# Weights of v without the ones' columns, the ones written into v's buffer once

## The edit

The v part of the combined weights and of the bias row no longer has the columns that make the ones: 96 columns in both layers instead of 100 (layer 0) and 108 (layer 1). GpSimd fills vA with 1 in the set-up, before the first product is let go. ScalarE's copy out of PSUM reads 96 columns a pair and writes each head's channels, leaving out the column of ones. Everything after vA is as it was.

```diff
-QKVCOLS = tuple(2 * QK[L] + VCOLS[L] for L in (0, 1))
+QKVCOLS = tuple(2 * QK[L] + C for L in (0, 1))
...
-        NZERO_FIRST, NZERO = 3, (6, 12)
+        NZERO_FIRST, NZERO = 4, (7, 14)
...
                     for p in range(PAIRS):
-                        mm = pe.matmul(g[0:PT, p * VCOLS[L]:(p + 1) * VCOLS[L]], xnT[L][:, p * PT:(p + 1) * PT], wqkv[L][:, 2 * QK[L]:QKVCOLS[L]],
+                        mm = pe.matmul(g[0:PT, p * C:(p + 1) * C], xnT[L][:, p * PT:(p + 1) * PT], wqkv[L][:, 2 * QK[L]:QKVCOLS[L]],
                                        start=(p == 0), stop=(p == PAIRS - 1), skip_group_check=True)
...
-                    act.activation(vA[L][:, :, :].rearrange("p a c -> p (a c)"), ps[bank_of[f"v{L}"]][0:PT, 0:PAIRS * VCOLS[L]], ACT.Copy)\
+                    act.activation(free(vA[L][:, 0, 0:1], (HD[L] + 1, PAIRS * NH[L]), (1, HD[L])),
+                                   free(ps[bank_of[f"v{L}"]][0:PT, 0:1], (HD[L], PAIRS * NH[L]), (1, HD[L])), ACT.Copy)\
                        .then_inc(s_ve[L], 1)
...
-            fills = {L: ((xnT[L][C:C + 1, :], 1.0), (xqT_high[L][C:C + 1, :].bitcast(f32), 1.0), (xqT_low[L][C:C + 1, :].bitcast(f32), 0.0),
+            fills = {L: ((xnT[L][C:C + 1, :], 1.0), (xqT_high[L][C:C + 1, :].bitcast(f32), 1.0), (xqT_low[L][C:C + 1, :].bitcast(f32), 0.0), (vA[L][:, :, :], 1.0),
                          (kM[L][:, :, :], 0.0), (vM[L][:, :, :, :, :], 0.0), (oT[L][C:C + 1, :], 1.0)) for L in (0, 1)}
...
                 pool.wait_ge(s_xn["A0"], 2)
-                fill(1, 0, 6)
+                fill(1, 0, 7)
                 last_column(1)
...
-            fill(0, NZERO_FIRST, 6)
+            fill(0, NZERO_FIRST, 7)
...
-    values = np.full(weights.shape[:-1] + (2, NH[L] // 2, HD[L] + 1), ones, np.float32)
-    values[..., :HD[L]] = np.moveaxis(v.reshape(v.shape[:-1] + (NH[L] // 2, 2, HD[L])), -2, -3)
-    out[..., 2 * QK[L]:] = values.reshape(values.shape[:-3] + (VCOLS[L],))
+    out[..., 2 * QK[L]:] = np.moveaxis(v.reshape(v.shape[:-1] + (NH[L] // 2, 2, HD[L])), -2, -3).reshape(v.shape)
```

More of the change, by code:

```diff
@@ L1361, in _qk_columns, with _qkv @@
     return rows
-def _qkv(weights, L, ones):
+def _qkv(weights, L):
     q, k, v = weights[..., :C], weights[..., C:2 * C], weights[..., 2 * C:]
@@ L1389, in host_arrays @@
         a[f"par96_{L}"] = np.concatenate(
-            [col(get("g1")), col(get("b1")), col(get("g2")), col(get("b2")), _qkv(get("qkv_w"), L, 0), get("w1")], 1)
+            [col(get("g1")), col(get("b1")), col(get("g2")), col(get("b2")), _qkv(get("qkv_w"), L), get("w1")], 1)
         chunks = lambda v: v.reshape(HCH, 128).T
@@ L1394, in host_arrays @@
             norm3 + [chunks(get("c1")), get("w2").reshape(HCH, 128, C).transpose(1, 0, 2).reshape(128, -1), np.zeros((128, PAD), np.float32)], 1)
-        a[f"rows{L}"] = _qkv(get("qkv_b"), L, 1)[None]
+        a[f"rows{L}"] = _qkv(get("qkv_b"), L)[None]
         a[f"cols{L}"] = np.tile(get("c2")[None], (PT, 1))
```

## The program it belongs to

```python
def layer(x):
    h = windows(roll(_ln(x, g1, b1)))                 # 49 tokens each
    q, k, v = split(h @ qkv_w + qkv_b)                # per head
    attn = einsum('wqhd,wkhd->whqk', q * scale, k) + rel_bias + mask
    attn = softmax(attn, axis=-1)
    o = einsum('whqk,wkhd->wqhd', attn, v)
    x = x + unroll(o @ proj_w + proj_b)
    m = gelu(_ln(x, g2, b2) @ fc1_w + fc1_b)
    m = _ln(m, g3, b3)                                # layer 0 only
    return x + m @ fc2_w + fc2_b
```

## Baseline

| | before |
|---|---|
| time, median of 3 (range) | 853.1 us (851.85 to 854.17) |
| time of the profiled execution | 853.57 us |
| its span on the slowest core | 851.8 us |
| TensorE busy | 837.7 us, 98% |
| VectorE busy | 676.9 us, 79% |
| ScalarE busy | 636.2 us, 75% |
| GpSimd busy | 696.5 us, 82% |
| TensorE in the chain of waits | 90% |
| products of v (L551) in that chain | 6% |

### One profiled run, no edit

One profiled execution on the slowest core, in us unless ns is written; L12 is line 12 of the kernel. 1 busy time (PEld: TensorE's weight loads), 2 busy tenths in 40 slices (PEclk: granted clock), 3 DMA queues, 4 the chain that ended last, 5 costly groups with the idle time before them and its releaser, 6 DMA issues.

```text
span 851.8 us, 35917 instructions; the slowest of 8 cores (847.9 to 851.8 us)
## 1 busy us (share of the span) xinstructions
PE 837.7 (98%) x13459; PEld 750.7 (88%) x13459; DVE 676.9 (79%) x2433; ACT 636.2 (75%) x1292; POOL 696.5 (82%) x802
## 2 busy tenths in 40 slices
PE   9999999999999999999999999999999999999998
PEld 4578899999999999999998999999999999988866
DVE  6548988888898888888987888898888888977752
ACT  3456777878877778887777888877777887777654
POOL 6567988988988889888888888888888888878841
PEclk9999999999999999999999999999999999999999
DMA  5011111111111111111111111111111111111000
GB/s 118 24 28 35 36 47 40 43 41 35 40 41 49 47 40 40 37 40 42 43 48 40 39 40 40 40 40 49 45 43 39 36 39 36 37 41 32 24 24 16
DMA packets 69762, 34.37 MB, mean 40 GB/s; under 512 B 55830, under 2 KB 69272, under 8 KB 69592
## 3 DMA queue, kind: packets, MB, share of 16 engines
q1 hardware_dynamic: 69592, 32.08, 15.1%
HBM read 6.37 MB, written 4.82 MB: 13 GB/s over the span
## 4 chain that ended last, share of the span: by engine, by line
PE 90%; DMA 2%; SPq 2%; DVE 2%; issue 2%; POOL 1%; ACT 1%; DVEq 0%; POOLq 0%
PE ps L491 21%; PE ps L678 14%; PE ps L611 12%; PE ps L574 9%; PE ps L508 6%; PE ps L511 6%; PE ps L509 6%; PE ps L551 6%; PE ps L642 5%; PE ps L486 3%; DMA kM<-kT 2%; PE ps L690 2%; SPq L392 1%; DMA x_in<-in_x 1%; DVE shifted L1052 0%
## 5 line engine op out<-in xcount | busy, mean ns | idle before, releaser
L1267 POOL TENSOR_TENSOR shifted<-shifted,negmax 113x392 f32<-113x392 f32 x256 | 211.2, 842 | 39.0 <-DVE negmax L1063 35.7
L834 ACT ACTIVATE probs<-shifted 113x392 f32<-113x392 f32 x256 | 129.3, 525 | 77.4 <-POOL shifted L1267 77.0
L842 ACT ACTIVATE probsT<-ps 98x392 f32<-98x392 f32 x256 | 122.9, 495 | 61.2 <-PE ps L491 61.0
L1052 DVE TENSOR_TENSOR shifted<-ps,table 113x392 f32<-113x392 f32 x256 | 134.7, 556 | 30.0 <-PE ps L574 30.0
L491 PE MATMUL ps<-ident,probs 113*98 113x113 f32 x1024 | 139.0, 263 | 1.5 <-DVE shifted L1052 1.2
L1063 DVE TENSOR_REDUCE negmax<-shifted 113x8 f32<-113x392 f32 x256 | 135.4, 550 | 1.1
L611 PEld LDWEIGHTS ps<-vM,probsT 98*49 98x49 f32 x4096 | 101.8, 125 | 20.8 <-issue 10.2
L491 PEld LDWEIGHTS ps<-ident,probs 113*98 113x98 f32 x1024 | 103.0, 128 | 17.7 <-issue 9.2
L611 PE MATMUL ps<-vM,probsT 98*49 98x18 f32 (+1 forms) x4096 | 112.1, 201 | 2.2 <-ACT probsT L842 1.4
L863 ACT ACTIVATE hid<-ps,bfc 128x392 f32<-128x392 f32 x192 | 104.7, 588 | 2.5 <-PE ps L511 1.3
L1259 POOL TENSOR_TENSOR hid_sq<-hid 128x392 f32<-128x392 f32 x96 | 77.9, 839 | 26.6 <-ACT hid L863 26.3
(11 more groups left out here) (110 smaller groups left out, 1920.6 us busy)
## 6 DMA issues: line engine op xcount, KB each, us to landing
kM<-kT SPq DMA_DIRECT2D x64, 85.8 KB
vM<-vA SPq DMA_DIRECT2D x128, 41.3 KB
vM<-vA SPq DMA_DIRECT2D x128, 38.3 KB
x_in<-in_x SPq DMA_DIRECT2D x32, 147.0 KB
kM<-kT SPq DMA_DIRECT2D x128, 36.8 KB
out_y<-y_out SPq DMA_DIRECT2D x32, 147.0 KB
tab<-in_tab SPq DMA_DIRECT2D x1, 392.0 KB, 4.9
par<-in_par SPq DMA_DIRECT2D x2, 152.5 KB, 6.2
```

Source lines behind the costliest of these rows:

```text
L834: act.activation(probs[:, buf, :], shifted[0:SP, buf, :], ACT.Exp).then_inc(s_ex[L], 1)
L842: act.activation(probsT[:, unit_buffer(L, u), :, :, :], free(ps[bank_of[f"T{L}{u}"]][0:PT, 0:1], (SP, 4), (64, 2), (1, TOK)), ACT.Copy).th ...
L1052: dve.tensor_tensor(shifted[0:SP, unit_buffer(L, u), :], ps[bank_of[f"sc{L}{u}"]][0:SP, 0:UNIT_COLS], table_of(x, L, u), ALU.add).then_inc ...
L1267: pool.tensor_tensor(s, s, free(negmax[:, buf, 0:1], (1, 8), (0, TOK)), ALU.add).then_inc(s_sh[L], 1)
```

## Measured

New time over old: 0.9958, so close to no change.

| | before | after |
|---|---|---|
| median, 19 executions each | 853.67 us | 849.21 us |
| time of the profiled execution | 853.57 us | 849.25 us |
| its span on the slowest core | 851.8 us | 847.5 us |
| TensorE busy | 837.7 us | 835.0 us |
| ScalarE busy | 636.2 us | 632.1 us |

The ratio of the times after to before is 0.9958, 95% interval 0.9949 to 0.9968. Of 853.67 us that is 3.6 us less, between 2.7 and 4.4 us. The few executions in which the cores of a die ran at a lower granted clock are left out of all ratios. The profiled execution of after, like that of before, shows a granted TensorE clock of nine tenths or more in each fortieth of the span.

A forecast was written before the change was run, and what follows sets the result against it. TensorE was taken to bound the kernel, busy 837.7 of 851.8 us. From 853.1 us, 2.2 us came off for v's products and 0.1 us was added for the fills: 851.0 us, range 849.2 to 853.0 us.

The forecast's parts named there:

- TensorE's time comes off the end almost whole: Whole kernel: TensorE is 90% of the chain of waits, so time taken out of its stream should shorten the kernel almost fully.
- Layer 1's group of v: Layer 1's eight v products per strip, 108 to 96 columns: 0.74 us before, forecast to save 0.04 to 0.08 us.
- The lower bound: Layer 1's v products: the projection, same weight shape and mostly 96 wide, takes 0.70 us, so 0.04 us saved.
- The upper bound: Layer 1's v products: scaling 0.74 us by 96/108 gives 0.66 us, so 0.08 us saved.
- Layer 0's group: Layer 0's eight v products per strip, 100 to 96 columns: 0.77 us before, forecast to save 0.03 us or nothing.
- the condition: Layer 0's v products save nothing if loading 98 weight columns, not the stream, already sets their pace.
- the sum for a strip: Both layers' v products together save 0.04 to 0.11 us a strip, likeliest 0.07; over 32 strips likeliest 2.2 us.
- the 0.3% that was given the best chance: Whole kernel: a time within 0.3% of before had chance 0.59, against 0.33 for faster and 0.08 for slower.
- The copy on ScalarE: Copy of v out of PSUM: 384 elements instead of 400 or 432, about 490 ns expected, off the path.
- The way to a slower kernel: ScalarE's copy takes 0.3 us longer, TensorE's transposes wait for half: 855.7 us; slower had chance 0.08 overall.
- The two fills of v's buffer with ones on GpSimd: Set-up: one more GpSimd fill per layer, about 0.4 us each; the first costs nothing, the second may delay the end.
- The 0.1 us that the forecast added: Term added to the forecast time for GpSimd's fills, of which the second may delay the end by 0.2 us.

## Review

### Why the prediction was right in direction and low in size

**The main cause.** TensorE sets the pace in the steady part, and a steady strip (from one group of layer 0's v products to the next, 32 in the kernel) got shorter on it: from 24.51 us on five cores and 24.48 us on three to 24.39 us on all, a mean of 0.11 us. 32 x 0.11 = 3.5 us, against 3.6 us measured (2.7 to 4.4 us). Half of it is shown to come from layer 1's v products, 96 columns wide in place of 108. They took 0.74 us in both kernels with 108 columns (the kernel before, and the same with its tiles moved) and 0.69 us in all four with 96, and the same again where only their width was varied within one kernel. The other half, 0.06 us a strip, lies in products that the change leaves alone, and its cause is open.

**That TensorE's time comes off the end almost whole** held for the change. Its chain of waits is 93% TensorE, and the gain per strip times 32 is the gain of the kernel. It can't be taken for a rule: with the change made in layer 1 alone and the tiles at their old addresses the strip was 24.39 us too, but the kernel gained only 1.6 us (0.8 to 2.5 us).

**Layer 1's group of v, said to save 0.04 to 0.08 us**, saves 0.05 us (0.74 to 0.69). That is 1.6 us in all. The lower bound, taken from a neighbour with the same weights and about the same width (0.70 us), was the good one. The upper bound, from scaling by columns, was not: with the width varied within one kernel, a column was worth 6 ns from 108 to 100 columns and under 1 ns below.

**Layer 0's group, said to save 0.03 us or nothing**, saves 4 ns (772 to 768), 0.1 us in all. The forecast named the condition, that the load of the 98 weight columns may already set the pace. Below 100 columns there is indeed a floor at 86 ns an instruction. That the load of the weights makes it rests on other products of the kernel: with one moving column they start 58 ns apart with 64 weight columns and 33 ns apart with 34, which carried on to 98 gives an estimate of 86 ns.

**The step that failed is the sum for a strip, "likeliest 0.07 us".** The forecast added up the two groups of v alone, which really saved 0.05 us, less than the 0.07 it took. It left the rest of the strip at its old length. The rest gained 0.04 us on every core, about half in the products of q, k and fc1 between layer 1's v and its projection and half in layer 0's products of k and q. On the five cores that had stood at 24.51 us it gained 0.03 us more, at fc1's first products. So 0.07 stood where 0.11 was measured, and 2.2 us where 3.5 were: one part too large and one left out. The measured time, 849.21 us, lies 0.01 us inside the range of 849.2 to 853.0 us, which is luck: repeated executions of this one kernel took 847.4 to 852.6 us. The gain, 0.42%, is beyond the 0.3% that was given the best chance.

**Where the further 0.06 us come from is open.** 0.04 of them are on every core. Moving the tiles in SBUF by the same 224 bytes in the kernel before shortened its strip only to 24.47 us and left the time as it was (ratio 0.9998, 0.9988 to 1.0008). Holding the tiles in the changed kernel at their old addresses gave 24.41 us. So the move isn't the cause by itself. Nor is layer 1's narrower group by itself: made in layer 1 alone, the change gave 24.39 us with the tiles at their old addresses and 24.42 us with them 160 bytes lower, and there only 0.01 of the 0.04 us was left. The place of the tiles thus seems to count by 0.01 to 0.03 us a strip, in either direction, unless it is the chip, as these last two ran on different ones. Another coincidence in time with the other engines is left as a guess.

**Open as well:** the changed kernel with its tiles held at the old addresses took a ratio of 0.9984, where its strip alone would give about 0.997, and layer 1 alone at the old addresses took 0.9981, where its strip would give about 0.996. Both were timed on a chip where the kernel before took 852.4 us, against 854.6 us on the chip where the change took 0.9951 and layer 1 alone with the tiles lower 0.9967. This difference of 2.2 us is as large as what is missing, and the change itself wasn't timed on the first chip. TensorE's waits for the DMAs that fill kM, the tile of keys, are a second candidate: 2.9 and 3.1 us a core in the profiles of the first two and 1.5 us in the first profile of the change. But a second profile of the change had 3.1 us with a ratio of 0.9951. One profile can't speak for all timed executions here, so this isn't settled.

**The copy on ScalarE** was forecast at about 490 ns and took 488, from 504 and 524. The way to a slower kernel that the forecast named, that writing runs of 8 elements makes the copy 0.3 us longer, didn't occur: the longest of 64 took 493 ns.

**The two fills of v's buffer with ones on GpSimd** were forecast at about 0.4 us each and took 437 and 462 ns. No delay from them can be seen: the fifth group of v began at a mean over the cores of 73.2 us before and 72.2 us after, and this moves by up to 0.8 us between kernels that differ only later. The 0.1 us that the forecast added for them can be neither confirmed nor denied.

### What to carry to other kernels

Where TensorE sets the pace with small products, read what a product costs from neighbours with the same weights and a narrower moving side before scaling by columns: here columns counted at 6 ns per group of eight above 100, and almost nothing below, so the narrower products paid in layer 1 (0.05 us a strip) and hardly in layer 0 (4 ns). Compare the length of a whole steady strip, not only the group that was changed: it showed twice the gain of the group, to a hundredth of a microsecond, in a single profile. A gain that shows in unchanged products may go away with the next build, as 0.03 us of it did here between two kernels with other pads. The 3.6 us gained are only about twice what waits for DMAs moved between two executions of the same kernel (1.6 us), so take it from many executions and from the steady strip, not from one span.

### What the runs showed of the hardware

- Groups of eight float32 instructions with 98 weight columns held TensorE for 0.74 us at 108 moving columns, 0.69 at 100, 0.69 at 96 and 0.66 at 64.
- Float32 instructions with one moving column started 58 ns apart with 64 weight columns and 33 ns apart with 34 (line L690 of the kernel before, steady part).
- ScalarE's copy of 384 elements out of PSUM took 488 ns as a mean over outputs in runs of 24 and of 8 elements, and 486 ns for runs of 8 alone (the kernel changed in layer 1 only). Its contiguous forms took 504 ns for 400 and 524 ns for 432 elements.
- The float32r products with the low weights of layer 0's q and k took 348 ns before, 341 ns after, 346 ns in the changed kernel with the old addresses, 341 ns in the kernel before with its tiles moved by 224 bytes, 340 ns with layer 1 alone at the old addresses, and 343 ns with layer 1 alone without pads. Neither the address nor the width of v alone sorts these.
